# Routing placed behind the last scan of each macro step, Newton steps on GpSimd, and one merged tile for the last shared rows

### Which function is being tuned?

```python
x = x + 0.5 * ffn(layernorm(x), ...)      # x: 4 x 1024 tokens of 128
x = x + mixer(layernorm(x), ...)
x = x + 0.5 * ffn(layernorm(x), ...)

# ffn: 64 experts of 88 rows, every expert computed for every token and weighted, and 176 shared rows
logits = x @ gate_w.T
scores = sigmoid(logits)
choice = scores + gate_bias
group_scores = sum(top_k(choice.reshape(T, 8, 8), 2))      # keep 4 of 8 groups
topk_idx = top_k(where(emask > 0, choice, 0), 8)           # keep 8 of 64 experts
rw = 2.5 * scores[topk_idx] / sum(scores[topk_idx])
out = einsum(silu(x @ Wg.T) * (x @ Wu.T) @ Wd.T, rw) + silu(x @ Sg.T) * (x @ Su.T) @ Sd.T

# mixer: u = x @ W_up; causal convolution of 3 taps on the left half; silu; delta, B, C;
#        a state scan over the 1024 tokens with 64 states in each of 128 channels; gate; W_down
h = exp(delta * A) * h + delta * B * x;  y = sum_n(h * C)
```

### Which lines change?

Four things. (1) The last tile of a job, with 48 gate and 48 up rows, becomes one product group: gate rows in the lower half of the partitions and up rows in the upper half; silu, product and down product of that slot work on 64 partitions. (2) The Newton steps behind the reciprocal root move from VectorE (three operations) to GpSimd (four). (3) Routing pieces no longer stand in gaps: for jobs 3 to 14 each macro step has an estimated room (in units of 10 ns), and pieces are put behind the last scan, at slot 3 of a step of five slots; jobs 1 and 2 have fixed places. (4) The other preparation steps (`MEAN`, `VAR`, `RSTD`, `SCALE`, `SPLIT`, `TANH`, `ROWS_OUT`) are placed anew, `CONV` goes to a slot behind the last scan, and `logits` gets a tile of its own.

```diff
+ROUTED = {0: 5}
 ...
 for _j in range(1, NJOBS):
 ...
-    _at = max((_j - 1) * TILES + {1: 7, 2: 0}.get(_j, -4), MIXED_AT[_blk] + 2 if _layer else 0)
-    _at = prepare_at(product_at(_at), _j, MEAN)
-    _at = prepare_at(product_at(_at + 2), _j, VAR)
-    _exp = prepare_at(exponentials_at(_at + 1), _j, RSTD)
-    _at = prepare_at(product_at(_exp + 2), _j, SCALE)
-    prepare_at(_at + 3, _j, SPLIT)
-    prepare_at(_exp + 3, _j, TANH)
-    _starts = range(_exp + 3, SLOTS) if _last else [s for s in GAPS if s >= _exp + 4]
-    for _start, _parts in zip(_starts, LAST_PARTS if _last else PARTS):
-        for _behind, *_part in _parts:
-            _at = prepare_at(_start + _behind, _j, ROUTE, *_part)
-    _at = prepare_at(product_at(_at + 2), _j, ROWS_OUT)
+    if not _last:
+        ROUTED[_j] = next(s for s in range(_j * TILES - 4, 0, -1) if s not in TAKEN and
+                          IN_MACRO.get(s, (0, 2, 5))[1:] in ((2, 4), (2, 5)))
+        TAKEN.add(put(PREPARE, ROUTED[_j], _j, ROWS_OUT))
+    _at = max(SPLITS[_j - 1] + 3, ROUTED[_j - 1] - 10, 7, MIXED_AT[_blk] + 2 if _layer else 0)
+    _at = put(PREPARE, product_at(_at), _j, MEAN)
+    _at = put(PREPARE, product_at(_at + (2 if _j < NJOBS - 2 else 1)), _j, VAR)
+    _exp = put(PREPARE, exponentials_at(max(_at + 1, ROUTED[_j - 1] - 2)), _j, RSTD)
+    SCORED[_j] = put(PREPARE, _exp + 3, _j, TANH)
+    _at = longer(put(PREPARE, product_at(_exp + 2), _j, SCALE), 70)
+    SPLITS[_j] = put(PREPARE, max(_at + 3, (_j - 1) * TILES + 1), _j, SPLIT)
 ...
-        _steps[CONV] = _steps[TAP] + 1
+        _steps[CONV] = next(s for s in range(_steps[TAP] + 1, SLOTS) if IN_MACRO[s][1:] in ((3, 5), (4, 5)))
 ...
+ROUTE_LENGTHS = [43, 20, 20, *[26] * 4, *[22] * 4, 22, 40, 60, 20, 42, 65, 90, 44, 42, 18, 18, 43]
+NO_PORT = (12, 13, 16, 17)
+def room(m):
+    n = macro_start(m + 1) - macro_start(m)
+    own = sum(s in TAKEN for s in range(macro_start(m), macro_start(m + 1)))
+    return 147 * n + 95 * own - 650 - LENGTH_ON_DVE.get(m, 0)
+def pieces(first, last, share):
+    laid, at = [], 0
+    for m in range(MACROS):
+        n = macro_start(m + 1) - macro_start(m)
+        left = share * room(m)
+        for behind, most in ((3, 150 * max(1, share) if n == 5 or share > 1 else 0),):
+            end, most = at, min(left, most if first <= macro_start(m) + behind <= last else 0)
+            while end < ROUTE_STEPS and sum(ROUTE_LENGTHS[at:end + 1]) <= most:
+                end += 1
+            if end > at:
+                laid.append((macro_start(m) + behind, at, end))
 ...
+for _j in range(1, NJOBS - 1):
+    if _j == 1:
+        _laid = [(18 + 4 * k, *_part) for k, _part in enumerate(LAST_PARTS)]
+    elif _j == 2:
+        _laid = [(SCORED[2] + 3 + 3 * k, *_part) for k, _part in enumerate(
+            ((0, 3), (3, 7), (7, 12), (12, 14), (14, 16), (16, 18), (18, 20), (20, 23)))]
+    else:
+        _laid = next(filter(None, (pieces(SCORED[_j] + 1, ROUTED[_j] - 2, share / 20) for share in range(8, 200))))
+    for _at, *_part in _laid:
+        put(PREPARE, _at, _j, ROUTE, *_part, not all(k in NO_PORT for k in range(*_part)))
 ...
-                for w, name, ready in ((wg, "g", s_g), (wu, "u", s_u)):
+                for w, name, ready in ((wg, "g", s_g), (wu, "u", s_u))[0:2 if i < TILES - 1 else 1]:
 ...
-                mm(Y_FFN, wd[:, i * P:(i + 1) * P], hid[:, t % H_RING * BLK:(t % H_RING + 1) * BLK],
+                rows = slice(0 if i < TILES - 1 else P // 2, P)
+                mm(Y_FFN, wd[rows, i * P:(i + 1) * P], hid[rows, t % H_RING * BLK:(t % H_RING + 1) * BLK],
 ...
-            def newton(log, to, v, guessed, stepped, done, count):      # VectorE
 ...
+            def newton(log, to, v, guessed, stepped, done, count):      # GpSimd
+                pool.wait_ge(guessed, count)
+                pool.tensor_tensor(log[:, :], to[:, :], to[:, :], ALU.mult).then_inc(stepped, 1)
+                pool.wait_ge(stepped, 3 * count - 2)
+                pool.tensor_tensor(log[:, :], log[:, :], v[:, :], ALU.mult).then_inc(stepped, 1)
+                pool.wait_ge(stepped, 3 * count - 1)
+                pool.tensor_scalar(log[:, :], log[:, :], -0.5, 1.5, ALU.mult, ALU.add).then_inc(stepped, 1)
+                pool.wait_ge(stepped, 3 * count)
+                pool.tensor_tensor(to[:, :], log[:, :], to[:, :], ALU.mult).then_inc(done, 1)
```

More of the change, by code:

```diff
@@ L89, in exponentials_at, with put, longer @@
     return min(s for s in EXPONENTIALS if s >= slot)
-SKIPS, MIXES = {}, {}
+PREPARE, MIXER, SKIPS, MIXES = {}, {}, {}, {}
+LENGTH_ON_DVE = {}
+PRODUCTS = {}
+def put(table, slot, *what):
+    table.setdefault(slot, []).append(what)
+    return slot
+def longer(slot, length):
+    if slot in IN_MACRO:
+        m = IN_MACRO[slot][0]
+        LENGTH_ON_DVE[m] = LENGTH_ON_DVE.get(m, 0) + length
+    return slot
 for _n in range(NBLK):
     _at = macro_start(SETS * (_n + 1))
-    SKIPS[_at + (2 if _at < LAST_SLOT else 1)] = _n
-    MIXES[product_at(_at + (6 if _at < LAST_SLOT else 3))] = _n
+    SKIPS[longer(_at + (2 if _at < LAST_SLOT else 1), 74)] = _n
+    MIXES[longer(product_at(_at + (6 if _at < LAST_SLOT else 3)), 73)] = _n
 MIXED_AT = {_n: _at for _at, _n in MIXES.items()}
@@ L108 @@
 ROUTE_STEPS = 23
[L109 to L123, removed]
+LAST_PARTS = ((0, 7), (7, 13), (13, 16), (16, 18), (18, 23))
+ROUTED = {0: 5}
+for _slot, _part in enumerate(LAST_PARTS):
+    put(PREPARE, _slot, 0, ROUTE, *_part, False)
+put(PREPARE, ROUTED[0], 0, ROWS_OUT)
+SPLITS, SCORED = {0: 0}, {0: 0}
 for _j in range(1, NJOBS):
@@ L126 @@
     _last = _j == NJOBS - 1
-    _at = max((_j - 1) * TILES + {1: 7, 2: 0}.get(_j, -4), MIXED_AT[_blk] + 2 if _layer else 0)
-    _at = prepare_at(product_at(_at), _j, MEAN)
-    _at = prepare_at(product_at(_at + 2), _j, VAR)
-    _exp = prepare_at(exponentials_at(_at + 1), _j, RSTD)
-    _at = prepare_at(product_at(_exp + 2), _j, SCALE)
-    prepare_at(_at + 3, _j, SPLIT)
-    prepare_at(_exp + 3, _j, TANH)
-    _starts = range(_exp + 3, SLOTS) if _last else [s for s in GAPS if s >= _exp + 4]
-    for _start, _parts in zip(_starts, LAST_PARTS if _last else PARTS):
-        for _behind, *_part in _parts:
-            _at = prepare_at(_start + _behind, _j, ROUTE, *_part)
-    _at = prepare_at(product_at(_at + 2), _j, ROWS_OUT)
-    assert _at < _j * TILES, (_j, _at)
+    if not _last:
[9 more added lines that the diff above has]
+    SPLITS[_j] = put(PREPARE, max(_at + 3, (_j - 1) * TILES + 1), _j, SPLIT)
+    longer((_j + 1) * TILES + LAG - 1, 68)
+for _slot, _part in enumerate(LAST_PARTS, SCORED[NJOBS - 1]):
+    _at = put(PREPARE, _slot, NJOBS - 1, ROUTE, *_part, False)
+ROUTED[NJOBS - 1] = put(PREPARE, product_at(_at + 2), NJOBS - 1, ROWS_OUT)
 LN_MEAN, LN_VAR, LN_RSTD, LN_SPREAD, LEFT, RIGHT, TAP, CONV, CONV_X, DELTA, BC, EXPS = range(12)
-MIXER = {}
 for _n in range(NBLK):
@@ L161 @@
         _steps[EXPS] = exponentials_at(max(macro_start(SETS * (_n - 1) + 12), _steps[BC] + 1))
+    for _s, _length in ((LN_SPREAD, 70), (CONV, 180), (BC, 76)):
+        longer(_steps[_s], _length)
     for _s, _at in _steps.items():
-        MIXER.setdefault(_at, []).append((_n, _s))
+        put(MIXER, _at, _n, _s)
+ROUTE_LENGTHS = [43, 20, 20, *[26] * 4, *[22] * 4, 22, 40, 60, 20, 42, 65, 90, 44, 42, 18, 18, 43]
[15 more added lines that the diff above has]
+                laid.append((macro_start(m) + behind, at, end))
+                left -= sum(ROUTE_LENGTHS[at:end])
+                at = end
+    return laid if at == ROUTE_STEPS else None
+for _j in range(1, NJOBS - 1):
[8 more added lines that the diff above has]
+        put(PREPARE, _at, _j, ROUTE, *_part, not all(k in NO_PORT for k in range(*_part)))
+    assert _laid[-1][0] < ROUTED[_j] < _j * TILES - 2
 def downs_at(slot):
@@ L233, in macaron @@
         route = sb("route", [P, 4 * NE + NG * 12])
-        logits, score, choice, rest = [route[:, k * NE:(k + 1) * NE] for k in range(4)]
+        top, score, choice, rest = [route[:, k * NE:(k + 1) * NE] for k in range(4)]
         hi4, lo4 = [route[:, 4 * NE + k * NG * 4:4 * NE + (k + 1) * NG * 4] for k in range(2)]
         mn, ml = [route[:, 4 * NE + 8 * NG + k * NG * 2:4 * NE + 8 * NG + (k + 1) * NG * 2] for k in range(2)]
-        top8, gleft, gmask = [logits[:, a * SUB:b * SUB] for a, b in ((0, 16), (16, 28), (28, 36))]
+        top8, gleft, gmask = [top[:, a * SUB:b * SUB] for a, b in ((0, 16), (16, 28), (28, 36))]
         top8 = top8.rearrange("p (k t e) -> p k t e", k=2, t=SUB)
         gleft = gleft.rearrange("p (t g) -> p t g", t=SUB)
+        logits = sb("logits", [P, NE])
         gscore = sb("gscore", [P, SUB, GPAD])
@@ L319, in macaron @@
         for t in range(SLOTS):
-            product(("g", t), s_silu, t + 1)
-            product(("u", t), s_prod, t + 1)
+            if t % TILES < TILES - 1:
+                product(("g", t), s_silu, t + 1)
+                product(("u", t), s_prod, t + 1)
+            else:
+                product(("g", t), s_prod, t + 1)
```

(55 more changed lines are left out.)

### What does the profiler show before the change?

The page is one execution under the profiler, slowest core; times in us unless marked ns, Lnnn a source line. Parts: engine busy times, 40 slices in busy tenths (PEclk is TensorE's granted clock), DMA queues, the critical chain, the costliest instruction groups (busy, mean ns, idle before and its releaser), DMA issues. The chain is left out here.

```text
span 2019.0 us, 25745 instructions
## 1 busy us (share of the span) xinstructions
PE 1921.7 (95%) x7936; PEld 823.9 (41%) x7936; DVE 1682.1 (83%) x2625; ACT 1240.4 (61%) x1867; POOL 1615.6 (80%) x1527
## 2 busy tenths in 40 slices
PE   6999998989999999999999999999999999999999
PEld 3444343434434434344344433433434334334444
DVE  4635889899998898999999999899998999987533
ACT  4435676766766667666666766676657666664322
POOL 3646888898888888888888989788898898888454
PEclk9999999999999999999999999999999999999999
DMA  6001100210020002100110012000200121010000
GB/s 243 1 1 37 37 22 21 66 24 22 17 65 25 22 21 60 36 22 21 42 52 19 22 37 53 27 22 22 63 25 18 32 63 27 22 29 8 1 6 6
DMA packets 43337, 68.45 MB, mean 34 GB/s; under 512 B 13632, under 2 KB 14400, under 8 KB 42816
## 3 DMA queue, kind: packets, MB, share of 16 engines
q1 hardware_dynamic: 43200, 66.82, 12.2%
HBM read 45.80 MB, written 4.19 MB: 25 GB/s over the span
## 5 line engine op out<-in xcount | busy, mean ns | idle before, releaser
L989 POOL TENSOR_TENSOR hid<-hid,rw 128x512 f32<-128x512 f32 x704 | 894.7, 1283 | 178.5 <-DVE hid L870 143.8
L699 ACT ACTIVATE silu_g<-bank 128x512 f32<-128x512 f32 x736 | 426.5, 597 | 630.4 <-PE bank L431 620.3
L431 PE MATMUL bank<-hid,wd 128*128 128x512 f32 x1472 | 757.7, 599 | 9.0 <-POOL hid L989 8.0
L1000 POOL TENSOR_TENSOR arena<-arena 128x512 f32<-128x512 f32 x512 | 653.8, 1278 | 125.8 <-DVE arena L898 52.4
L870 DVE SCALAR_TENSOR_TENSOR hid<-bank,silu_g 128x512 f32<-128x512 f32 x736 | 489.5, 681 | 253.7 <-PE bank L431 160.1
L431 PE MATMUL bank<-xh,wu_high 128*128 128x512 f16 x1472 | 440.4, 381 | 60.3 <-DVE hid L870 57.0
L431 PE MATMUL bank<-xh,wg_high 128*128 128x512 f16 x1472 | 441.6, 382 | 12.5 <-ACT silu_g L699 9.0
L888 DVE TENSOR_TENSOR bank<-bank,arena 128x512 f32<-128x512 f32 x512 | 355.3, 694 | 28.6 <-PE bank L431 22.9
L898 DVE TENSOR_TENSOR_SCAN arena<-arena,carry,bank 128x512 f32<-128x512 f32 x256 | 327.7, 1280 | 9.0
L431 PEld LDWEIGHTS bank<-hid,wd 128*128 128x128 f32 x1472 | 274.6, 191 | 144.2 <-issue 37.8
L692 ACT ACTIVATE arena<-arena,a_neg 128x512 f32<-128x512 f32 x512 | 327.5, 711 | 1.2
(11 more groups left out here) (100 smaller groups left out, 843.9 us busy)
## 6 DMA issues: line engine op xcount, KB each, us to landing
arena<-bc_rows SPq DMA_DIRECT2D x512, 64.0 KB, 2.1
arena<-m_sq SPq DMA_DIRECT2D x128, 64.0 KB, 2.0
arena<-m_cent SPq DMA_DIRECT2D x128, 64.0 KB, 2.0
arena<-weights_in SPq DMA_DIRECT2D x11, 512.0 KB, 11.2
wd<-wd_in SPq DMA_DIRECT2D x2, 1472.0 KB, 12.3
bc_rows<-bc_sb SPq DMA_DIRECT2D x8, 256.0 KB, 2.3
out<-x SPq DMA_DIRECT2D x8, 256.0 KB, 2.1
x<-x_in SPq DMA_DIRECT2D x1, 1792.0 KB, 20.0
```

What stands on the lines that cost most here:

```text
L431: return pe.matmul(dst, lhsT, rhs, start=start, stop=stop)
L699: act.activation(silu_g[:, t % S_RING * BLK:(t % S_RING + 1) * BLK], bank[:, at(("g", t)), :], ACT.Silu, scale=1.0 / WS).then_inc(s_silu, 1)
L989: pool.tensor_tensor(h, h, rw[:, j % 2 * BLK:(j % 2 + 1) * BLK], ALU.mult).then_inc(s_hid, 1)
L1000: pool.tensor_tensor(s, s, c_row[u % C_RING], ALU.mult).then_inc(s_term, 1)
```

### How long did it take before?

| | us |
|---|---|
| median of 3 runs | 2017.19 (2014.99 to 2018.11) |
| the profiled execution, its own time | 2020.74 |
| its span | 2019.0 |
| TensorE busy | 1921.7 (95%) |
| VectorE busy | 1682.1 (83%) |
| GpSimd busy | 1615.6 (80%) |
| ScalarE busy | 1240.4 (61%) |
| mean granted TensorE clock, share of full | 0.995 |
| GpSimd's waits that end with an operation on tile `route` | 91.3 (45.1 + 29.6 + 16.6) |

### What was predicted before the run?

The prediction took TensorE as the bound, busy 1921.7 of 2019.0 us, with VectorE close behind in the scan stage. Its terms summed as 2017 - 9 - 4 - 1 = 2003 us, range 1990 to 2014 us.

### Faster or slower?

Change in run time: -0.38%.

| | before | after |
|---|---|---|
| median, us | 2016.8 (6 runs) | 2009.28 (6 runs, 2008.06 to 2010.01) |
| ratio | | 0.9962, 95% interval 0.9950 to 0.9974 |
| the profiled execution, its own time | 2020.74 | 2008.22 |
| its span | 2019.0 | 2006.4 |

What follows compares the result with a forecast made beforehand.

Steps and rivals of the forecast that it cites:

- the first term: Last slot of each job on TensorE: three up products go, 10.4 us in 16 jobs, counted as 9 us.
- The other two: TensorE's stalls for VectorE's product, 4 us recovered out of 54, and Newton steps leaving VectorE, 1 us.
- The merged tile, 9 us forecast: Last slot of each job: TensorE loses three up products, 0.65 us; down product, silu and product stay; 9 us counted.
- The stalls, 4 us forecast: TensorE's idle time ahead of the up products: routing leaves the gap but delays the next slot's product; 4 of 54 us recovered.
- 8.7 us per job: Length of the routing that returns behind the last scan, taken from the lengths in the diff.
- Newton, 1 us forecast: 24 passes of 0.54 us leave VectorE, 13 us, about a tenth of it on a stall: 1 us.
- GpSimd has room: GpSimd, busy 346 of 400 us, can take four small Newton operations; the spread product comes two slots later.
- The way to the other side: Behind the last scan: about 60 pieces each add a net 0.3 us stall, giving 2025 us; chance of slower 0.07.
- The clock: TensorE was taken to run at full clock throughout its busy 1921.7 of 2019.0 us.

### Why was the prediction right in sign and twice too large?

The main cause: the kernel gained 7.5 us (2016.8 to 2009.28 us) in two parts of about 4 us each. The merged tile alone took the kernel before to 2014.0 us; everything else without it to 2013.5 us. The second part is a balance of large terms: measured on the changed kernel, routing's place is worth 21 us (2030.5 us with the pieces in the next gap) and Newton's place 10 us (2019.1 us with it back on VectorE), while the meeting of routing with GpSimd's state product keeps 10 us back (1999.6 us with that one product delayed). The forecast was 2003 us: 9 us from the merged tile, 4 from stalls, 1 from Newton. So nearly all of the excess is the first term (9 against 4). The other two, 5 us together against 4 measured, came out close by luck: neither has the size that the prediction gave it, as the runs below show.

**The merged tile, 9 us forecast: right in kind, mis-sized.** The prediction called it certain that the three up products of each job's last slot go, 10.4 us of TensorE's time. The tile measured 4 us, by two routes (with it alone 2014.0 us, and the changed kernel 4.2 us slower without it). The prediction said that the down product of that slot stays as it was. It did not: it became 64 rows high, and between the up product ahead of it and the gate product behind, 1.07 us became 1.36 us, so that 0.36 of the 0.65 us per job was left, 5.8 us in 16 jobs. Giving those 0.29 us back by a product over all 128 rows made the kernel only 1.3 us faster: in the profiled executions TensorE was busy 6.3 us less and idle 5.3 us more, 4.3 us of that in the scan stage (207 to 1838 us), where 13 of the 16 merged tiles lie. There work taken off TensorE comes back for the most part as waiting for other engines. The prediction named that limit and still counted those tiles nearly in full.

**The stalls, 4 us forecast: the delay in the gap was right, the 4 us an estimate without a working.** The prediction said that routing in the gap (VectorE's first two scans of a macro step, ahead of the first slot's product) delays TensorE. That it delays VectorE's product, and with it the bank that the up products need, is shown: with the pieces back in the next gap the kernel took 2030.5 us, and TensorE's idle time ahead of the up products rose from 33.9 to 48.7 us. Against the kernel before, that idle time fell by 23 us, while the waits ahead of the down products and of the spread root rose by 16, so that TensorE's idle time as a whole fell by 6.5 us. The prediction said that routing would delay the next slot's product instead; it left out why it is dearer there. Behind the last scan GpSimd is in the middle of 1.27 us operations, while it waits in the gap. VectorE's routing operations that start beside one run until it ends, and 68 of the 78 stretched ones have both inputs in SBUF: 65.2 us of stretching against 36.6 us. The prediction also took routing as 8.7 us per job from the lengths in the diff; they sum to 7.8 us. That figure does not enter its sum. Delaying GpSimd's fourth state product behind the piece took this to 37.2 us and the kernel to 1999.6 us.

**Newton, 1 us forecast: mis-sized.** For the root's Newton steps, moved from VectorE to GpSimd, the prediction took 0.54 us for a pass from one pass that ran undisturbed, and put a tenth of the time on a stall. The groups of the profile before had the mean within reach:

```profile
L759 DVE SCALAR_TENSOR_TENSOR f_log<-f_log,f_var 128x4 f32<-128x4 f32 x16 | 10.4, 651 | 0.6
L761 DVE SCALAR_TENSOR_TENSOR f_rstd<-f_log,f_rstd 128x4 f32<-128x4 f32 x16 | 4.8, 298 | 0.6
```

The middle step's mean is 651 ns where the chosen pass had 170. All 24 passes together took 26.3 us, 1.10 us each, and 1.36 us each (32.6 us) when put back into the changed kernel, which they made 10 us slower: about a third of their time counted, not a tenth. Part of the gain is paid back, as TensorE waits 4.5 us for GpSimd's root in the changed kernel. That "GpSimd has room" also depends on place: with routing and the layernorm steps at their old slots and the merged tile in both kernels, moving Newton to GpSimd made it 5.4 us slower (2014.0 to 2019.5 us), because GpSimd came to it behind state products that waited 5.72 us for a DMA. The two placements and the two engines, all with the merged tile:

| | Newton on VectorE | Newton on GpSimd |
|---|---|---|
| old placement | 2014.0 | 2019.5 |
| new placement | 2019.1 | 2009.3 |

Either move alone costs 5 us, both together gain 5. A sum of separate terms, as the prediction made it, could not find this. Which wait makes the pair work was not tried by itself.

**The way to the other side** (the pieces behind the last scan delay the next slot's product and hold GpSimd, 18 us by the prediction) exists, and is worth about 10 us by the run with the delayed state product; it was smaller than what left the gap. The run with the delayed product also changes the order of GpSimd's work, so the 10 us are not shown to be the shorter routing operations alone.

**The clock has a small share.** The prediction took it as full throughout, but behind some stalls TensorE's granted clock falls to the lower of its two levels, 1.2 of 2.4 GHz, for a stretch. In the kernel before, behind a stall of 2.07 us, it is 0.50 of full from 1246 to 1249 us, and a pair of down products takes 1.91 us, where an ordinary one takes 1.02:

```profile
1245.29 0.60 PE L431 MATMUL bank<-xh,wu_high 128*128 128x512 f16 x2 [2.07 <-DVE hid L870]
1245.73 0.42 PE L431 MATMUL bank<-xh,wu_low 128*128 128x512 f16 x1
1245.95 1.91 PE L431 MATMUL bank<-hid,wd 128*128 128x512 f32 x2
```

The mean granted clock is 0.9963 over 25 runs of the kernel before and 0.9973 over the six runs after. That is 15 and 11 us at the lower level (twice the missing share, times the span), of which half is lost, so at most 2 of the 7.5 us. With the pieces in the next gap it is 0.9932, 27 us, so at most 8 of the 21 us by which that run is slower than the changed kernel.

What stays open: the parts of the new placement other than routing's and Newton's (the layernorm steps, the convolution's slot, the separate tile for the logits) were not tried one by one.

### What carries over to other kernels?

Price an operation by the mean of all its rows, not by one row, and look at what its neighbour engine does in the slot that it moves to: the same four routing operations took 0.96 us beside an idle GpSimd and 3.76 us beside a busy one. Where two engines are both near full, work taken off the busiest one is worth less than its length, and changes of placement must be measured together, as two that cost 5 us each alone gained 5 us as a pair. A product of another height among products of 128 rows pays about 0.3 us for it; zero weights avoid that.

### What did the hardware show that was not expected?

A change from 128 to 64 rows in TensorE's product costs 0.10 us ahead (0.31 us from the up product to it, where 0.21 is usual) and 0.19 us behind (1.05 us to the next gate product against 0.86), since the weight loads do not run ahead across it.

TensorE's clock fell to its lower level behind a stall of 2.07 us in the kernel before (granted clock 0.50 from 1246 to 1249 us, the down pair 1.91 us), but not behind every stall of that length: in the changed kernel TensorE stood idle for 2.35 us at 1566 us, and the granted clock stayed at 1.00.

Four operations of 4 elements per partition on GpSimd take 0.20 us each, and a whole Newton pass there 1.05 us (409.62 to 410.67 us). The three operations on VectorE take 0.54 us when nothing disturbs them, but 1.16 us in the mean from start to end in the kernel before, where half of the 24 passes had an operation that ended with one of GpSimd's 1.27 us operations.
